# LoRA down ahead of the base product, with score pairs between its halves

## The edit

On TensorE a round now does LoRA down in two halves ahead of the base product: the third score pair and the gate logits stand between the halves, the fourth score pair behind them, and then both base products and LoRA up. The second half of LoRA down also waits for the first y sum, which reads the bank that it writes. On ScalarE the split of the next x comes after the first split of the probabilities, and waits for all score pairs of the round, which read the tile it writes. VectorE's list takes the order below. The tail after the last round is as it was.

```diff
@@ TensorE, lora_down
                 pe.wait_ge(y_hi, NQ * (b + 1))
                 pe.wait_ge(y_lo, NQ * (b + 1))
+                if k == 1:
+                    pe.wait_ge(y_sum, NQ * b + 1)
@@ TensorE, front_and_back
                 scores(g, 0)
                 transpose_y(b, 1, True)
                 scores(g, 1)
+                lora_down(b, 0)
+                scores(g, 2)
+                coef_scores(b)
+                lora_down(b, 1)
+                scores(g, 3)
                 base(b, 0)
-                scores(g, 2)
                 base(b, 1)
-                scores(g, 3)
-                coef_scores(b)
-                lora_down(b, 0)
-                lora_down(b, 1)
@@ ScalarE, x_split
                 act.wait_ge(x_in, 16 * (g + 1))
+                if not (isinstance(g, int) and g < 2):
+                    act.wait_ge(s_mm, PAIRS * g)
@@ ScalarE, front_and_back
                 exp(g, 2)
+                probs_split(g, 0)
                 x_split(g + 1)
-                probs_split(g, 0)
                 h_split(b, 0)
@@ VectorE, front_and_back
                 y_rest(b, 0)
                 s_shifted(g, 0, False)
+                y_rest(b, 1)
+                s_shifted(g, 1, False)
                 y_total(b, 0)
                 y_total(b, 1)
                 s_maximum(g, 0)
-                y_rest(b, 1)
-                s_shifted(g, 1, False)
                 coef_1(b)
                 s_maximum(g, 1)
+                s_shifted(g, 2, False)
                 s_total(g, 0)
-                s_shifted(g, 2, False)
                 s_maximum(g, 2)
+                coef_2(b)
                 s_total(g, 1)
-                coef_2(b)
+                coef_3(b)
                 s_transpose(g, 0, False)
-                coef_3(b)
+                s_shifted(g, 3, False)
+                s_maximum(g, 3)
+                hidden(b, 0)
+                hidden(b, 1)
                 s_total(g, 2)
-                hidden(b, 0)
-                s_shifted(g, 3, False)
                 h_rest(b, 0)
-                hidden(b, 1)
-                s_maximum(g, 3)
                 s_transpose(g, 1, False)
                 h_rest(b, 1)
                 s_total(g, 3)
                 s_transpose(g, 2, False)
+                probs_rest(g, 2)
                 out_residual(b, 0)
-                probs_rest(g, 2)
                 s_transpose(g, 3, False)
@@ VectorE, last_front_and_back (cut): y_rest(b, 1), s_shifted(g, 1), coef_1(b) and coef_2(b) move up likewise
...
```

More of the change, by code:

```diff
@@ L1278, in last_front_and_back @@
                 s_shifted(g, 0, False)
-                y_total(b, 0)
-                s_maximum(g, 0)
                 y_rest(b, 1)
                 s_shifted(g, 1, False)
+                y_total(b, 0)
                 y_total(b, 1)
+                s_maximum(g, 0)
+                coef_1(b)
                 s_maximum(g, 1)
+                s_shifted(g, 2, False)
                 s_total(g, 0)
-                s_shifted(g, 2, False)
                 s_maximum(g, 2)
-                coef_1(b)
+                coef_2(b)
                 s_total(g, 1)
-                coef_2(b)
                 s_transpose(g, 0, False)
```

## The program it belongs to

```python
x = x + attn(cond(x))      # cond: a 32x32 channel mix for each sequence, weights mixed by a softmax of an MLP of cond_128
                           # attn: 32 heads of 16, one shared k and v, ALiBi bias, causal softmax, then Wo
x = x + ffn(cond2(x))      # cond2: grouped conv of 9 taps along the 512 columns, plus a context and a bias -> y

def ffn(y):
    base   = einsum('bsi,oi->bso', y, W_org)
    q      = einsum('bi,ki->bk', y.mean(axis=1), Wq)
    coeffs = softmax(einsum('bk,ek->be', q, lora_keys) / sqrt(128))      # the gate, 8 experts
    h      = einsum('bsi,eir->bser', y, lora_down)                       # rank 64
    return base + einsum('be,bser,ero->bso', coeffs, h, lora_up)
```

## Where the time went without the edit

| | |
|---|---|
| median of 3 runs | 415.81 us (413.96 to 415.96) |
| profiled execution, its time | 413.72 us |
| its span on the core | 411.9 us |
| TensorE (PE) busy | 373.2 us, 91% |
| VectorE (DVE) busy | 291.7 us, 71% |
| GpSimd (POOL) busy | 163.9 us, 40% |
| ScalarE (ACT) busy | 151.6 us, 37% |
| chain that ended last | PE 58%, DVE 25%, issue 5%, ACT 3% |

### One profiled run, no edit

How to read it: one execution, slowest core, us unless ns; L and a number is a source line. 1 busy time by engine, 2 the same in 40 slices (tenths; PEclk the granted TensorE clock), 3 DMA queues, 4 the chain that set the end, 5 groups by cost and what they waited for, 6 DMA issues and landing times.

```text
span 411.9 us, 6464 instructions
## 1 busy us (share of the span) xinstructions
PE 373.2 (91%) x2212; PEld 327.9 (80%) x2212; DVE 291.7 (71%) x505; ACT 151.6 (37%) x275; POOL 163.9 (40%) x138
## 2 busy tenths in 40 slices
PE   2776758999999999999999999999999999978896
PEld 1566656988898888897898889888989789877685
DVE  1796884589756985699649985697569854985343
ACT  3643514324523352433432452245233434233300
POOL 6536790139411860169014931196107701530000
PEclk9979957999999999999999999999999999989999
DMA  8453210310242014300341024102420035001301
GB/s 271 137 176 106 76 51 28 102 53 1 102 116 66 0 51 130 99 0 25 102 113 40 0 102 118 60 0 73 125 82 0 25 114 144 0 0 36 119 2 51
DMA packets 23934, 29.82 MB, mean 72 GB/s; under 512 B 2544, under 2 KB 12784, under 8 KB 23920
## 3 DMA queue, kind: packets, MB, share of 16 engines
q1 hardware_dynamic: 23360, 28.31, 22.2%
q10 hardware_dynamic: 560, 1.32, 0.9%
HBM read 19.13 MB, written 8.39 MB: 67 GB/s over the span
## 4 chain that ended last, share of the span: by engine, by line
PE 58%; DVE 25%; issue 5%; ACT 3%; DMA 3%; POOL 2%; SPq 2%; ACTq 0%; DVEq 0%; POOLq 0%
PE rows L358 8%; PE rows L360 7%; PE rows L359 7%; PE feat L358 6%; PE feat L360 6%; PE feat L359 6%; DVE soft L1058 4%; DVE ssum L1068 4%; PE aux L358 3%; DVE smx L1063 3%; PE aux L360 3%; PE aux L359 3%; PE feat L410 2%; DMA keep<-in_keep 2%; DVE o_h L1048 2%
## 5 line engine op out<-in xcount | busy, mean ns | idle before, releaser
L863 POOL TENSOR_TENSOR soft<-soft,smx 128x512 f32<-128x512 f32 x32 | 34.1, 1065 | 87.9 <-DVE smx L1063 87.1
L850 POOL TENSOR_TENSOR vdiag<-tmp,keep 128x1024 fp32r<-128x1024 f32 x8 | 16.1, 2008 | 98.5 <-DVE tmp L1032 98.5
L874 POOL TENSOR_TENSOR soft<-soft,srec 128x512 f32<-128x512 f32 x32 | 36.2, 1134 | 2.3 <-DVE srec L1070 2.2
L649 ACT ACTIVATE soft<-soft 128x512 f32<-128x512 f32 x32 | 20.1, 628 | 45.7 <-POOL soft L863 45.7
L358 PE MATMUL feat<-c_y,wd 128*128 128x256 f32 x128 | 36.9, 288 | 0.0
L360 PE MATMUL feat<-c_y,wq 128*128 128x256 f32 x128 | 36.2, 283 | 0.0
L358 PE MATMUL feat<-c_y,wq 128*128 128x256 f32 x128 | 36.1, 282 | 0.0
L359 PE MATMUL feat<-c_y,wd 128*128 128x256 f32 x128 | 36.1, 282 | 0.0
L359 PE MATMUL feat<-c_y,wq 128*128 128x256 f32 x128 | 36.0, 281 | 0.0
L360 PE MATMUL feat<-c_y,wd 128*128 128x256 f32 x128 | 35.9, 280 | 0.0
L613 ACT ACTIVATE probsT<-soft 128x512 fp32r<-128x512 f32 x32 | 20.1, 628 | 32.6 <-DVE soft L1081 32.6
(11 more groups left out here) (203 smaller groups left out, 1143.1 us busy)
## 6 DMA issues: line engine op xcount, KB each, us to landing
xin<-swap SPq DMA_DIRECT2D x16, 256.0 KB, 2.8
xin<-in_x SPq DMA_DIRECT2D x7, 512.0 KB, 3.4
x<-in_x SPq DMA_DIRECT2D x14, 256.0 KB, 2.6
swap<-x SPq DMA_DIRECT2D x14, 256.0 KB, 2.3
out<-x SPq DMA_DIRECT2D x14, 256.0 KB, 2.0
kdiag<-soft SPq DMA_DIRECT2D x64, 32.0 KB, 2.0
staging<-in_wq SPq DMA_DIRECT2D x3, 256.0 KB, 8.0
staging<-in_wo SPq DMA_DIRECT2D x3, 256.0 KB, 2.4
```

The source lines that it names most:

```text
L649: act.activation(soft[:, p % 3, :], soft[:, p % 3, :], ACT.Exp).then_inc(s_exp, 1)
L850: pool.tensor_tensor(vdiag[:, :, :, 0].rearrange("p s b c d -> p (s b) c d"), vnat.rearrange("p (n e) -> p n e", e=2 * HD)[:, :, HD:2 * HD ...
L863: pool.tensor_tensor(s, s, smx[:, p, :].unsqueeze(2).to_broadcast((P, 2 * HC, SEQ)), ALU.subtract).then_inc(s_sub, 1)
L874: pool.tensor_tensor(s, s, srec[:, p, :].unsqueeze(2).to_broadcast((P, 2 * HC, SEQ)), ALU.mult).then_inc(s_norm, 1)
```

## Forecast, written ahead of the run

TensorE was taken to bound the loop; new waits of 0.9 and 1.0 us less the old 0.8 gave 1.1 us a round, perhaps 0.2 less, about 6 us in six rounds: 421.5 us, range 416.5 to 424.5.

## On the chip

New time over old: 1.0498, so slower.

The kernel after took 435.9 us (433.02 to 438.61, 4 runs), the kernel before beside it 414.88 us (4 runs): a ratio of 1.0498, interval 1.0456 to 1.0541. It is 5% slower, some 21 us, where 421.5 us had been predicted. The profiled execution is the one of 438.61 us, with a span of 436.8 us.

What follows compares the result with a forecast made beforehand.

Steps and rivals of the forecast that it cites:

- TensorE bounds the loop: Whole loop: TensorE is busy 43.52 us of a 44.20 us round, so the change can win at most 0.77 us a round.
- LoRA down meets a new wait of 0.9 us: At LoRA down: TensorE arrives at 218.32, but the second y half's remainder lets it start only at about 219.3.
- LoRA up waits 1.0 us: At LoRA up: two VectorE steps of 0.60 us each delay the first hidden remainder to about 233.3; TensorE is ready at 232.3.
- The loss of a round is the two waits at LoRA down and LoRA up: Per round: 0.9 + 1.0 - 0.8 = 1.1 us more idle, perhaps 0.2 us less; six rounds give about 6 us.
- the prediction's way to a gain: VectorE's queue closes up with 0.68 us remainders and both waits vanish: 6 x 0.77 us less, about 411 us; faster 0.17.
- The direction, slower: Whole kernel: slower was given 0.68, same 0.15, faster 0.17.
- having LoRA down early doesn't help: At the hidden products after LoRA down: VectorE is behind with its queue, not short of input; no gain counted.

## Afterwards

### Why the prediction was wrong

The main cause of the slowdown is that the two small products at the end of the gate (64x32, about 0.2 us each where nothing meets them) fell into a run of GpSimd's operations and took 2.05 us instead of 1.05 before. They stand ahead of both paths that set the round: one to the first hidden remainder, for which LoRA up waits, and one through the first transpose of the probabilities to their last remainder, for which the attention product waits. With their second operand read from PSUM, and no step of any list moved, they took 0.45 us and the kernel 424.0 us instead of 435.9; the kernel before takes about 415 us.

- TensorE bounds the loop, so that a round is its work and its waits: right. TensorE is busy 43.86 us of a round of 47.14 us after and 43.54 of 44.30 us before; 2.5 of the 2.84 us that the round lost are waits.
- LoRA down meets a new wait of 0.9 us, because it needs both halves of y: right, 0.89 us in each round.
- LoRA up waits 1.0 us, since the second hidden product and the fourth maximum now stand ahead of the first hidden remainder: mis-sized, it was 2.02 us. The two steps were counted rightly at 1.2 us. What failed is the step that the remainder ends only by these two later, with all other durations as in the trace before: it ended 2.4 us later in the round (18.2 us into it against 15.8), since the gate's pair grew by 1.0 us. Its first product ended when GpSimd's subtraction ended and its second when GpSimd's next operation ended. With the pair at 0.45 us LoRA up waited 0.78 us. The Trainium skill, in "SBUF — State Buffer", section "SBUF: two separate sides", says that a VectorE operation with two SBUF inputs and a GpSimd operation that reads SBUF lock each other out for a whole instruction; the traces agree, with 2.05 us for the pair with both inputs in SBUF and 0.45 us with one in PSUM.
- The loss of a round is the two waits at LoRA down and LoRA up, about 1 us more than before, so six rounds give about 6 us: this step failed most; a round lost 2.84 us at full clock. The round has a second path, through the first transpose, ScalarE's split of the next x (its high part), GpSimd's x remainders (its low part) and fourth subtraction, and the last probability remainder, for which the attention product waits. In every kernel of the table the round is the start of that remainder plus 20.6 us. The diff had put the gate ahead of the first transpose and the x split behind ScalarE's first split, both on this path, and the prediction read neither as a cost. With the first hidden remainder moved ahead of those two steps again LoRA up waited only 0.8 us, and the kernel still took 433.6 us; with ScalarE's x split then put back ahead of its first split of the probabilities it took 423.9 us. This path was nearly as long in the kernel before, where the attention product started 0.15 us after the last remainder ended. So the prediction's way to a gain, about 411 us if the waits at LoRA down and LoRA up vanished, would have met it too.

| kernel | round, us | LoRA up waits | last remainder, us into the round | time, us |
|---|---|---|---|---|
| before | 44.30 | 0.76 | 23.72 | 415 |
| after (round without a fall of the clock) | 47.14 | 2.02 | 26.54 | 435.9 |
| first hidden remainder early | 47.18 | 0.82 | 26.58 | 433.6 |
| that, and x split first | 45.54 | 0.26 | 24.95 | 423.9 |
| gate's last step behind the fourth maximum | 45.9 | 0.78 | 25.30 | 424.4 |
| gate's operand in PSUM | 45.89 | 0.78 | 25.30 | 424.0 |

- The clock was not in the prediction. In the profiled execution, the slowest of the four, the granted clock fell from 1.00 (2.4 GHz) to about 0.5 (1.2 GHz) behind LoRA up's wait of 2.0 us in five of six rounds, and such rounds took 48.1 instead of 47.14 us. With matmuls filling the wait it stayed at 1.00 through the loop, and the median was 434.5 us: 1.4 us less, within the spread of the runs.
- The direction, slower, came in part from the right place: TensorE did wait at LoRA up for a late VectorE, but it was late by the length of two short steps nearly as much as by the longer list. That having LoRA down early doesn't help was right: VectorE came to the hidden products late by its own list, without idling for LoRA down.

Of the 21 us, 11.9 go when the gate's meeting with GpSimd is taken away. A round is then 1.25 us shorter, 7.5 us in six; the rest is left to the falls of the clock, which go too, and to the spread of the runs. Not all of the meeting is the change's: on the path to LoRA up 0.6 us of it stood in the kernel before (1.05 us against 0.45), while on the other path the first transpose ran ahead of it. Nor is this the only way to win so much: with the meeting left in, the first hidden remainder early and the x split first together gave 12.0 us (423.9). The shares overlap, since what sets the round is the later of two paths.

The other 9 us (424.0 less 415) go with three waits of 0.89, 0.78 and 0.35 us in a round where one of 0.76 us stood: 1.26 us more, 7.6 us in six rounds, and 0.3 us a round of busy time. With the gate's products short, the last remainder still starts 1.58 us later in the round than before (25.30 against 23.72). Most of that stands in the traces at the split of the next x, which starts 1.15 us later (12.75 against 11.60 us into the round): ScalarE's third exponential ahead of it starts 0.63 us later, and its first split of the probabilities now stands ahead of it, for 0.53 us. What each of these would give alone no run settles. With VectorE's old list and only the second y remainder early the kernel took 422.1 us, and there other steps met GpSimd: the hidden remainder took 1.68 us and the expert product 0.90. TensorE's new order without any such shift was not tried.

About 3.7 us of the difference between the two profiled spans lies ahead of the first y context add (87.1 us after, 83.4 before). That stretch varied from 83.1 to 87.2 us over the profiled kernels, so it is not laid to the change. The tail after the loop was no longer than before (62.3 us against 62.8).

### What to carry to other kernels

When a list of VectorE is reordered, check every operation with two SBUF operands against what GpSimd does at its new time: a step of 0.2 us cost 1 us here, and a PSUM operand took it out of the way. Follow each path that closes the loop, also those through engines that are mostly idle, before summing waits: here a wait cut from 2.0 to 0.8 us came back on the next path. An early operand gains nothing if the engine that consumes it comes to it late by its own list.

### What had not been expected of the hardware

The length of VectorE's operations with two SBUF operands went with what GpSimd ran at the time: for the same work the pair of gate products took 0.45 us where GpSimd was idle, 1.05 us where one GpSimd operation ran and none followed at once, and 2.05 us where a second followed. The first hidden remainder took 0.80 to 1.68 us; that GpSimd is the reason was tried on the pair only. TensorE's granted clock fell to about half behind five of six waits of 2.02 to 2.04 us, with TensorE busy ahead of the wait, and stayed at 1.00 through the loop of the kernel before, behind waits of 0.74 to 0.77 us.
